# Columns of x loaded ahead of most rows, and the squares of six groups instead of four taken by ScalarE

**Profiler page.** The page is one execution under the profiler, slowest core; times in us unless marked ns, Lnnn a source line. Parts: engine busy times, 40 slices in busy tenths (PEclk is TensorE's granted clock), DMA queues, the critical chain, the costliest instruction groups (busy, mean ns, idle before and its releaser), DMA issues.

```text
span 450.1 us, 11800 instructions
## 1 busy us (share of the span) xinstructions
PE 394.0 (88%) x3655; PEld 350.7 (78%) x3656; DVE 361.8 (80%) x964; ACT 276.3 (61%) x689; POOL 196.0 (44%) x222
## 2 busy tenths in 40 slices
PE   4999497699799898989899898989899998797897
PEld 4989387698789797979788887878798676575785
DVE  3688856789798887969686878778889978989967
ACT  2696275675576656567475666566668758465413
POOL 4368334355456565656456455547563100000010
PEclk9999599899999999999899999999999999999969
DMA  8973445355556465555535554544550350323132
GB/s 257 251 240 93 143 142 181 106 158 168 131 160 183 139 180 159 148 149 166 157 123 163 163 159 121 172 146 141 164 166 18 88 139 11 93 73 93 25 95 70
DMA packets 59459, 62.26 MB, mean 138 GB/s; under 512 B 23198, under 2 KB 46626, under 8 KB 59296
## 3 DMA queue, kind: packets, MB, share of 16 engines
q1 hardware_dynamic: 53728, 52.69, 40.1%
q0 software_dynamic: 4544, 8.86, 6.7%
q10 hardware_dynamic: 1152, 0.27, 0.3%
HBM read 51.44 MB, written 10.81 MB: 138 GB/s over the span
## 4 chain that ended last, share of the span: by engine, by line
PE 56%; DVE 13%; ACT 11%; another core or an unknown queue 9%; issue 7%; DMA 2%; SPq 0%; ACTq 0%; DVEq 0%
PE bank L1371 12%; PE bank L1388 9%; PE bank L1378 7%; PE bank L1337 5%; PE bank L1301 4%; PE bank L1402 3%; PE bank L1414 3%; PE bank L1224 3%; ACT act L1102 2%; ACT qbd L1072 2%; PE bank L1232 2%; DVE rsum L790 2%; PE bank L1362 2%; ACT kT L1065 2%
## 5 line engine op out<-in xcount | busy, mean ns | idle before, releaser
L486 POOL DMA_INDIRECT scratch_ys<-ysb,pair x71 | 75.4, 1061 | 113.1 <-ACT ysb L1115 99.6
L1371 PE MATMUL bank<-xsT,w_sb 128*128 128x128 f32 x568 | 82.6, 290 | 26.4 <-ACT xsT L1109 24.5
L1371 PEld LDWEIGHTS bank<-xsT,w_sb 128*128 128x128 f32 x568 | 70.7, 195 | 34.4 <-ACT xsT L1109 28.1
L479 POOL DMA_INDIRECT xsb<-scratch_xn,token x71 | 73.0, 1028 | 28.9 <-issue 18.8
L1388 PE MATMUL bank<-w_sb,inter 128*128 x568 | 77.1, 280 | 2.0 <-DVE inter L831 0.9
L1388 PEld LDWEIGHTS bank<-w_sb,inter 128*128 128x128 f32 x568 | 70.6, 196 | 3.6 <-issue 3.5
L1378 PE MATMUL bank<-xsT,w_sb 128*128 128x128 f32 x426 | 61.4, 282 | 0.0
L827 DVE TENSOR_TENSOR inter<-bank,act 64x128 f32<-64x128 f32 x71 | 20.9, 295 | 47.2 <-remote 22.4
L1378 PEld LDWEIGHTS bank<-xsT,w_sb 128*128 128x128 f32 x426 | 55.3, 198 | 0.1
L1101 ACT ACTIVATE act<-bank 64x128 f32<-64x128 f32 x71 | 19.2, 270 | 53.6 <-remote 28.4
L831 DVE TENSOR_TENSOR inter<-bank,act 128x384 f32<-128x384 f32 x71 | 39.6, 558 | 4.5 <-ACT xsT L1109 1.5
(11 more groups left out here) (183 smaller groups left out, 803.2 us busy)
## 6 DMA issues: line engine op xcount, KB each, us to landing
w_sb<-in_w SPq DMA_DIRECT2D x71, 448.0 KB
w_sb<-scratch_ys SPq DMA_DIRECT2D x16, 256.0 KB, 3.4
xT<-in_xt SPq DMA_DIRECT2D x8, 256.0 KB, 6.1
x_sb<-in_x SPq DMA_DIRECT2D x8, 256.0 KB, 6.8
w_sb<-in_w SPq DMA_DIRECT2D x1, 2048.0 KB, 10.1
scratch_xn<-xn_sb SPq DMA_DIRECT2D x8, 256.0 KB, 5.5
scratch_turned<-on SPq DMA_DIRECT2D x15, 128.0 KB
outT<-scratch_turned SPq DMA_DIRECT2D x60, 32.0 KB
```

The costliest lines, as they stand in the source:

```text
L479: nc.gpsimd.indirect_dma_start(xsb[:, j % 3, :], None, xn, bass.IndirectOffsetOnAxis(ap=token[:, j:j + 1], axis=0)).then_inc(slots_in[j % ...
L486: nc.gpsimd.indirect_dma_start(ys, bass.IndirectOffsetOnAxis(ap=pair[:, j:j + 1], axis=0), ysb[:, j % 3, :], None, bounds_check=2 * NTOK - ...
L1371: last = nc.tensor.matmul(h1_bank[i % 3][:, c * P:(c + 1) * P], w13_sb[:, i % 3, c * P:(c + 1) * P], xsT[:, p, :], start=True, stop=True)
```

**Starting point.**

| | before |
| --- | --- |
| median of 3 runs | 452.38 us (447.61 to 471.42) |
| the profiled execution, its own time | 451.93 us |
| its span | 450.1 us |
| PE busy | 394.0 us (88%) |
| DVE busy | 361.8 us (80%) |
| ACT busy | 276.3 us (61%) |
| POOL busy | 196.0 us (44%) |
| moved by DMA | 62.26 MB, mean 138 GB/s |

**Task.**

```python
xn = _layernorm(x, axis=-1)                   # (x - mean) / sqrt(var + 1e-5)
x = x + attn_ref(xn, ...) + ffn_ref(xn, gate_w, w1, w2, w3)

# attn_ref: a second layernorm (g1, b1), q, k, v (16 heads of 8, 4 kv heads), rope,
# softmax over a window of 32, @ Wo + bo, residual, layernorm (g2, b2), gelu MLP of 512
# ffn_ref: scores = xn @ gate_w.T; the two best of 8 experts of each token, with weights;
# y = sum over the experts of (silu(xn @ w1[e].T) * (xn @ w3[e].T) * g) @ w2[e].T
```

**Change tried.**

`BY_STATS` goes from 4 to 2, so groups 2 and 3 get their variance from ScalarE's squares and no longer from VectorE. The columns of groups 1 and 2 are issued before the first rows, and columns 3 and 4 before the second rows. On ScalarE the calls of `normalise`, `squares` and `keep_qkv` are in another order, and on TensorE `qkv(6)` moves behind the first `find_pairs` and `qkv(7)` behind the second.

```diff
--- before.py
+++ after.py
@@ -53,7 +53,7 @@
 CHUNK = 16
 CHUNKS = PAIRS // CHUNK
 SPLIT = 20
-BY_STATS = 4
+BY_STATS = 2
 QKV = (NH + 2 * NKV) * HD
 VW = NKV * HD + NKV
 NO_PAIR = 1e6
@@ -326,13 +326,15 @@
             def load_x(g):
                 sp.dma_start(x_sb[:, 4 * g:4 * g + 4, :], xv[:, 4 * g:4 * g + 4, :]).then_inc(x_in[g], 16)
 
-            load_xT(0)
-            for g in range(4):
-                load_xT(g + 1)
-                load_x(g)
+            for g in range(3):
+                load_xT(g)
+            load_x(0)
+            for g in range(3, 5):
+                load_xT(g)
+            load_x(1)
             for g in range(5, GROUPS_A):
                 load_xT(g)
-            for g in range(4, GROUPS_A):
+            for g in range(2, GROUPS_A):
                 load_x(g)
             small = [(places_sb, places), (place_id, column), (grid_sb, tilegrid), (bqkv_sb, bqkv), (cols_sb[:, 1:2], b1),
                      (cols_sb[:, 2:3], g2), (cols_sb[:, 3:4], b2), (cols_sb[:, 4:4 + FC], bf1), (cos_sb, cosf), (sin_sb, sinf),
@@ -1032,22 +1034,25 @@
             keep_scores(1)
             act.wait_ge(wc_psum, 1)
             nc.scalar.activation(wc_sb[:, 0:QKV], bank[3][:, 256:256 + QKV], ACT.Copy).then_inc(wc_ready, 1)
-            keep_scores(2)
-            keep_scores(3)
+            for g in range(2, 5):
+                keep_scores(g)
             normalise(0)
-            keep_scores(4)
-            normalise(1)
             keep_scores(5)
             keep_scores(6)
-            normalise(2)
+            normalise(1)
             keep_scores(7)
-            normalise(3)
-            for g in range(4):
-                squares(4 + g)
+            squares(2)
+            squares(3)
+            keep_qkv(0)
+            squares(4)
+            keep_qkv(1)
+            for g in range(2, 5):
+                normalise(g)
+                squares(g + 3)
                 keep_qkv(g)
-            for g in range(4, GROUPS_A):
+            for g in range(5, GROUPS_A):
+                normalise(g)
                 keep_qkv(g)
-                normalise(g)
             act.wait_ge(small_in, 16 * N_SMALL)
 
             def take_h2T(b):
@@ -1264,12 +1269,12 @@
             qkv(1)
             ranks(1, SPLIT, NT)
             nc.tensor.matmul(bank[7][:, NT * E:NT * E + E], ones_sb, incl[:, NT - 1], start=True, stop=True).then_inc(ranks_psum, 1)
-            for g in range(2, 7):
+            for g in range(2, 6):
                 qkv(g)
             for c in range(CHUNKS):
                 find_pairs(c)
-                if c == 0:
-                    qkv(7)
+                if c < 2:
+                    qkv(6 + c)
             pe.wait_ge(small_in, 16 * N_SMALL)
             nc.tensor.matmul(bank[3][:, 0:QKV], bc(b1c, [P, P]), wqkv_sb, start=True, stop=True).then_inc(bias_psum, 1)
 
```

**After the run.** New time over old: 1.0073, so slower.

The kernel after took 454.45 us (median of 33 runs, 451.06 to 461.91) against 452.15 us before (33 runs, 446.72 to 471.42). The medians differ by 2.3 us; the ratio, taken from undisturbed executions alone, is 1.0073 with a 95% interval of 1.0049 to 1.0096, so the kernel after is slower by 3.3 us, give or take 1.1 us. The profiled execution took 454.29 us with a span of 452.5 us, against 451.93 and 450.1 us. PE was busy 391.5 us, DVE 359.3, ACT 280.0 (276.3 before), POOL 197.9.

What follows compares the result with a forecast made beforehand. The prediction had TensorE limiting the gates stage and the added work on ScalarE, whose copies the q, k, v products await. Its sum, +2.2 to +3, say +2.5 us, made 452.4 into 454.9 us; it forecast 454.5, range 449 to 461.

Steps and rivals of the forecast that it cites:

- Columns that land earlier release nothing: Gates stage: TensorE is the limit, its products running without a break for 10.04 us, so earlier columns gain nothing.
- Taking statistics from VectorE releases nothing: Opening stage: with two groups' statistics gone, VectorE idles 3.24 us for the fifth group's scores, so nothing is gained.
- ScalarE's list ends about 4.6 us later: Opening stage: ten squares and normalisations instead of seven behind the first q, k, v copy; end near 46.0 us instead of 41.4.
- Tokens and heads come about 2.2 us later: End of opening stage: last sorting product ends 2.8 us later, less about 0.6 us of VectorE slack.
- The granted clock falls early: TensorE stalls drop the clock from 0.89 to 0.50; 13.33 us of work grow by 10.4, about 465 us; over 2% slower: 0.07.
- GpSimd's power and the last store come close to the path: Opening stage: the 5.44 us power and last store of normalised rows move later, which may add up to 1 us.
- The later loop does the same work: Loop after the opening stage: its work is unchanged, with no term of its own in the sum.

**Why the prediction was right, and what it had wrong.**

The prediction was 454.5 us, within a range of 449 to 461, with 0.91 for a change within 2%. Its sum came to a rise of 2.5 us on 452.4 and so to 454.9; the forecast was set 0.4 us lower. Measured were 454.45 us and a ratio of 1.0073 (1.0049 to 1.0096), a rise of 3.3 us. The direction and the range held, and so did the mechanism, ScalarE's copies coming late. One term of the sum was too small, and that the two times agree to 0.05 us is luck.

The main cause is the order of ScalarE's list in the opening stage. Before, nothing but groups of squares stood between the copies of q, k, v results of groups 0 to 3 (of the groups 0 to 7); the change puts a normalisation of about 1.6 us ahead of each copy from group 2 on. The copy of group 3 ends at 34.76 us instead of 32.18. TensorE sits idle 0.89 and 2.28 us, its clock falls to half, and the attention heads start at 55.81 us instead of 52.09. With the copies put ahead of the normalisations and all the rest of the change kept, ScalarE's work included, the heads start at 51.66 us and the ratio to the kernel before is 1.0012 (0.9961 to 1.0064). With that order alone put into the kernel before, the heads start 4.8 us later and the ratio is 1.0212 (1.0149 to 1.0276). The new order of loads and the two added groups of squares cost nothing that the opening stage shows.

Point by point:

- "Columns that land earlier release nothing" held. With the loads and TensorE's order changed alone the heads start at 52.26 us (52.09 before), and with the loads put back into the kernel after they start at 55.48 us (55.81).
- "Taking statistics from VectorE releases nothing" held: its wait for the fifth group's scores grew from 3.24 to 5.04 us.
- "ScalarE's list ends about 4.6 us later", from ten pieces behind the first copy instead of seven, was nearly right. The last copy ends at 46.4 us (45.55 + 0.88) against 46.0 as predicted, though 0.79 us of that is a wait for TensorE. What made it later is the order, not the two added groups of squares. They lie ahead of the first copy, where ScalarE would have waited: with four groups on VectorE again and the new order kept, the heads are as late as with the change (35.30 us after the first q, k, v product, against 35.34), and ScalarE is only less busy.
- "Tokens and heads come about 2.2 us later" is the term that was mis-sized. They came 3.7 us later; the last sorting product ended 4.1 us later (49.97 us against 45.85) where 2.8 was laid out, and VectorE had 0.4 us of slack where 0.6 was. Counted from the first q, k, v product the heads are 3.95 us later. The sum priced the delayed q, k, v groups at the 1.3 us that they take at full clock, and at half clock they took 2.38 and 2.65 us. With products added in the two stalls, so that the granted clock stayed at 1.00, the heads came 33.55 us after the first q, k, v product, against 31.39 before: an added delay of 2.2 us, the predicted number. The clock is the other 1.8 us (35.34 - 33.55).
- "The granted clock falls early" was held for the way to a much slower end, 465 us. The fall did come, but it cost 1.8 us and not 10.4. It lasted from about 35 to 42 us instead of the whole stretch, and the four groups of sorting products, 8.8 of the 13.33 us of work there, take 2.2 us each at either clock.
- "GpSimd's power and the last store come close to the path" was not needed. The chain of waits goes through the sorting products and VectorE's work on them. The power ends at 48.0 us (42.55 + 5.44), ahead of the 52.67 us at which VectorE begins the first heads, and the first gathered rows are transposed straight behind the heads' transposes, at 57.32 us as at 53.60 before, so the last store held nothing up. This allowance of up to 1 us covered nothing, while the clock stood in the sum at nothing.
- "The later loop does the same work" held for the pair of traces: the copies of gathered rows for the first expert tile and the last are both 3.7 us later. Behind them the tails differ by 1.3 us (109.6 and 108.3), which leaves 2.4 us between these two executions.

The Trainium skill, "TensorE: Matmul & The Clock Gate", section "What's actually happening", says that TensorE's clock is gated by how busy the array has been, between 1.2 and 2.4 GHz. The trace agrees: TensorE was busy 0.72 of 3.00 us, and then the granted clock went from 1.00 to 0.50; with products added so that it was busy 2.69 of 3.00 us in the same stretch it stayed at 1.00.

Two things stay open. The run with loads and TensorE's order alone had a ratio of 1.0056 (1.0016 to 1.0096) with an unchanged opening stage, and the run with added products had 1.0094 (1.0050 to 1.0138) with an opening stage 1.8 us shorter than the kernel after. The ratios from so few runs don't rank kernels that are 2 us apart, so the split into wait and clock is shown for the opening stage and not for the whole 3.3 us. That the order costs whole time is shown by the kernel before with that order alone, where about half of the 2.1% is accounted for; with the copies first the ratio fell to 1.0012, but its interval overlaps that of the change.

**What to carry to other kernels.**

On an engine that serves another, look at the order of its list before its amount of work: 3.1 us of added squares cost nothing where the engine waited anyway, and the same normalisations put ahead of the copies instead of behind them made a difference of 4 us. When a change lets TensorE idle between short groups of float32 products, price the products behind the gap at half clock as well; here the half clock brought the delay from 2.2 to 3.95 us. For effects under 1%, a milestone in the trace settles the mechanism sooner than the whole time, but it doesn't replace it.

**What the runs showed of the hardware.**

The sorting products (float16, 128x128 weights, 72 columns) took 2.2 us a group at either granted clock, while a group of q, k, v products (float32, 192 columns) took 2.65 us at 0.50 and 1.30 at 1.00. Instructions of the kernel after by line, with least, median and longest ns: first the sorting products from 37.0 to 39.3 us at a granted clock of 0.50, then from 45.6 us at 1.00.

```profile
L1251 PE MATMUL bank<-gT_sb,S x16: 311/320/323, 37.0 to 39.1; 128*128 128x72 f16 x16
L1251 PEld LDWEIGHTS bank<-gT_sb,S x15: 143/147/168, 37.0 to 38.9; 128*128 128x128 f16 x15
```

```profile
L1251 PE MATMUL bank<-gT_sb,S x16: 301/320/326, 45.4 to 47.4; 128*128 128x72 f16 x16
L1251 PEld LDWEIGHTS bank<-gT_sb,S x14: 143/147/157, 45.5 to 47.3; 128*128 128x128 f16 x14
```

Then the weight loads of the q, k, v products of the same kernel, from 39 to 42 us at 0.50 and from 44 us at 1.00.

```profile
L1237 PEld LDWEIGHTS bank<-wc_sb,xT x8: 312/338/338, 39.1 to 41.2; 128*128 128x128 f32 x8
```

```profile
L1237 PEld LDWEIGHTS bank<-wc_sb,xT x8: 188/190/210, 43.9 to 45.0; 128*128 128x128 f32 x8
```

The Trainium skill, "TensorE: Matmul & The Clock Gate", section "LDWEIGHTS (loading the stationary operand)", gives a load of weights in ns as its columns divided by 1.2. That comes to an estimate of 107 ns for 128 columns. The trace does not agree: the float16 loads take 147 ns at both clocks, and the float32 loads 190 ns at 1.00 and 338 ns at 0.50, so the measurement decides.
